# A decoder layer on one core: decay matrices scanned twice instead of stored, and the order of three pieces of work around them

## The edit

The scanned decays are no longer stored: the raw rows are loaded again in the later phase and scanned there a second time, in two halves of eight heads, with the diagonal betas (`DIH`) made anew by GpSimd; `bo_b` is moved because `DIH` lies over it. The reading of the diagonal blocks moves from sync's queue to ScalarE's, all but two blocks of the last batch. The transposes of the inverse's columns are put in groups: three between the convolutions, the rest behind them, with other PSUM banks. In the expert phase the first rows are split after six pieces of weights on ScalarE and three on VectorE; before, it was after eight on both.

```diff
...
         CN.append(place(cur, "CN1", [P, len(S2T), D]))
-        bo_b = place(cur, "bo_b", [T, D])
         nw_b = place(cur, "nw_b", [T, D])
         Wr = place(cur, "Wr", [P, KC, E])
+        bo_b = place(cur, "bo_b", [T, D])
+        DIH = at("DH", [T, H // 2, T], 229344 - size([T, H // 2, T]))
...
-        Ed = dram("Ed", [B, T, H, T])
         Bd = dram("Bd", [B, T, H * T])
...
+        def diagonal_blocks(eng, b, blocks):
+            for i, s0, w in blocks:
+                eng.dma_start(DG[b * H:(b + 1) * H, i, 0:w, 0:w], diag_block(b, i, s0, w)).then_inc(S("dg_in"), 16)
+
         block = stack.enter_context(nc.Block())
...
-            def diagonal_blocks(b, blocks):
-                sp.wait_ge(S(f"bd_out{b % 2}"), 16 * NB * (b // 2 + 1))
-                for i, s0, w in blocks:
-                    sp.dma_start(DG[b * H:(b + 1) * H, i, 0:w, 0:w], diag_block(b, i, s0, w)).then_inc(S("dg_in"), 16)
-
-            def decays_out(b):
-                sp.wait_ge(S("e_done"), b + 1)
-                sp.dma_start(Ed[b], EB[b % NE][:].rearrange("r (h t) -> r h t", h=H)).then_inc(S(f"ed_out{b % NE}"), 16)
-
-            for b in range(B):
-                if b + 1 < B:
-                    decays_out(b)
+            for b in range(B):
                 sp.wait_ge(S("bb_done"), b + 1)
-                if b + NE < B:
-                    sp.wait_ge(S(f"ed_out{b % NE}"), 16 * (b // NE + 1))
-                    decay_rows(b + NE)
                 for i, s0, w in BLK:
                     sp.dma_start(Bd[b, s0:s0 + w, H * s0:], BB[b % 2][s0:s0 + w, H * s0:]).then_inc(S(f"bd_out{b % 2}"), 16)
-                if b:
-                    diagonal_blocks(b - 1, BLK)
-            diagonal_blocks(B - 1, BLK[0:2])
-            decays_out(B - 1)
+                if b + NE < B:
+                    decay_rows(b + NE)
+            sp.wait_ge(S(f"bd_out{(B - 1) % 2}"), 16 * NB * B // 2)
+            diagonal_blocks(sp, B - 1, BLK[0:2])
             sp.wait_ge(S("dg_in"), 16 * NB * B)
...
             def decays(b):
-                sp.dma_start(EE[b % 2][:], Ed[b]).then_inc(S(f"ee_in{b % 2}"), 16)
+                sp.dma_start(EE[b % 2][:].rearrange("r h t -> r (h t)"), Ad[b].rearrange("h t -> (h t)").partition_broadcast(T)).then_inc(S(f"ee_in{b % 2}"), 16)
...
-            for n in range(NE):
-                sp.wait_ge(S(f"ed_out{n}"), 16 * len(range(n, B, NE)))
+            sp.wait_ge(S("bb_done"), B)
             sp.wait_ge(S("bd_out0"), 16 * NB * B // 2)
...
+            def beta_diagonals(b):
+                for half in (0, 1):
+                    if 2 * b + half:
+                        pool.wait_ge(S("scan_c"), 2 * b + half)
+                    heads = slice(H // 2 * half, H // 2 * (half + 1))
+                    pool.tensor_tensor(DIH[:], gtok[:, b, H:][:, heads].unsqueeze(2).broadcast_to([T, H // 2, T]),
+                                       ident[0:T, 0:T].unsqueeze(1).broadcast_to([T, H // 2, T]), ALU.mult).then_inc(S("dih_done"), 1)
+
+            pool.wait_ge(S("xb_done"), B)
+            beta_diagonals(0)
+            beta_diagonals(1)
             scaled_mask(0)
...
             pool.wait_ge(S("rows_zero"), 16 * ZPARTS)
+            beta_diagonals(2)
             for b in range(B):
...
                     scaled_mask(b + 2)
+                if b + 3 < B:
+                    beta_diagonals(b + 3)
             to_experts(B - 1)
...
-            def convolve(n, buf, banks):
-                for c in range(KC):
+            def convolve(n, buf, banks, chunks):
+                for c in chunks:
                     pe.wait_ge(S("cq_set" if n else "cw_set"), (c + 1) * TAPS)
...
-            convolve(0, PBv, PS[0:4])
-            convolve(1, PBq, PS[4:8])
+            def inverses_transposed(steps):
+                for n in steps:
+                    if n >= 2:
+                        pe.wait_ge(S("mt_ev"), n - 1)
+                    for s in range(4 * n, 4 * n + 4):
+                        if s < 32:
+                            pe.wait_ge(S("mi_col"), max(s, 1))
+                        else:
+                            pe.wait_ge(S("mi_tail"), s)
+                        last = pe.transpose(PS[n % 2][0:T, (s % 4) * P:(s % 4 + 1) * P], MI[:, s, :], ident[:])
+                    last.then_inc(S("mt_pe"), 1)
+
+            convolve(0, PBv, PS[0:4], range(KC))
+            convolve(1, PBq, PS[4:8], (0, 1))
             pe.wait_ge(S("cv_act"), 8)
+            inverses_transposed(range(0, 3))
+            convolve(1, PBq, PS[4:8], (2, 3))
             for b in range(B):
...
-            pe.wait_ge(S("cv_act"), 16)
-            for n in range(MT_STEPS):
-                if n >= 2:
-                    pe.wait_ge(S("mt_ev"), n - 1)
-                for s in range(4 * n, 4 * n + 4):
-                    if s < 32:
-                        pe.wait_ge(S("mi_col"), max(s, 1))
-                    else:
-                        pe.wait_ge(S("mi_tail"), s)
-                    last = pe.transpose(PS[4 + n % 2][0:T, (s % 4) * P:(s % 4 + 1) * P], MI[:, s, :], ident[:])
-                last.then_inc(S("mt_pe"), 1)
+            inverses_transposed(range(3, MT_STEPS))
             pe.wait_ge(S("mt_ev"), MT_STEPS)
...
                 pe.wait_ge(S("sq_sum"), KC - 1)
+                pe.wait_ge(S("cv_act"), 16)
                 for b in range(B):
...
-            def convolved(n, t, banks):
-                for c in range(KC):
+            def convolved(n, t, banks, chunks):
+                for c in chunks:
                     for hf in (0, 1):
...
             act.activation(k_nrm[:], k_sq[:], ACT.Sqrt).then_inc(S("kn_act"), 1)
-            values_and_queries(range(V_FIRST, 16))
+            done = V_FIRST
+            for b in range(B):
+                if b:
+                    act.wait_ge(S(f"bd_out{(b - 1) % 2}"), 16 * NB * ((b - 1) // 2 + 1))
+                    diagonal_blocks(act, b - 1, BLK)
+                upto = V_FIRST + (16 - V_FIRST) * (b + 1) // B
+                values_and_queries(range(done, upto))
+                done = upto
             act.wait_ge(S(f"bd_out{(B - 1) % 2}"), 16 * NB * B // 2)
-            i, s0, w = BLK[-1]
-            act.dma_start(DG[(B - 1) * H:, i, 0:w, 0:w], diag_block(B - 1, i, s0, w)).then_inc(S("dg_in"), 16)
+            diagonal_blocks(act, B - 1, BLK[2:])
             act.wait_ge(S("bd_out0"), 16 * NB * B // 2)
...
                     act.activation(tap_mats[1][c][:, j, :], ident[:], ACT.Copy, scale=w_conv[:, 1, c, j:j + 1]).then_inc(S("cq_set"), 1)
-            convolved(0, vT, PS[0:4])
-            convolved(1, qT, PS[4:8])
+            def inverses(steps):
+                for n in steps:
+                    act.wait_ge(S("mt_pe"), n + 1)
+                    act.activation(MT[:, :, 4 * n:4 * n + 4].rearrange("t b s -> t s b"),
+                                   PS[n % 2][0:T, :].rearrange("t (s b) -> t s b", s=4), ACT.Copy).then_inc(S("mt_ev"), 1)
+
+            convolved(0, vT, PS[0:4], range(KC))
+            convolved(1, qT, PS[4:8], (0, 1))
+            inverses(range(0, 3))
+            convolved(1, qT, PS[4:8], (2, 3))
             for b in range(B):
...
+            inverses(range(3, 6))
             for c in range(KC):
...
                 act.activation(SQq[:, c], qT[:, c], ACT.Square).then_inc(S("sq_act"), 1)
-            for n in range(NE):
-                act.wait_ge(S(f"ed_out{n}"), 16 * len(range(n, B, NE)))
-            for n in range(MT_STEPS):
-                act.wait_ge(S("mt_pe"), n + 1)
-                act.activation(MT[:, :, 4 * n:4 * n + 4].rearrange("t b s -> t s b"),
-                               PS[4 + n % 2][0:T, :].rearrange("t (s b) -> t s b", s=4), ACT.Copy).then_inc(S("mt_ev"), 1)
+            inverses(range(6, MT_STEPS))
...
             act.wait_ge(S("xy_done"), B)
-            for n in range(EARLY, 8):
+            for n in range(EARLY, SLOTS + 2):
                 weights_high(0, n)
             rows_high(1)
-            for n in range(8, PIECES):
+            for n in range(SLOTS + 2, PIECES):
                 weights_high(0, n)
...
+            dve.wait_ge(S("mi_tail"), LAST - 1)
             dve.wait_ge(S("sq_act"), KC)
...
             own(ts(al[:], al[:], -0.5, 2.0, ALU.max, ALU.min))
+            def rescanned(b):
+                dve.wait_ge(S(f"ee_in{b % 2}"), 16 * (b // 2 + 1))
+                for half in (0, 1):
+                    dve.wait_ge(S("dih_done"), 2 * b + half + 1)
+                    rows = EE[b % 2][:, H // 2 * half:H // 2 * (half + 1), :].rearrange("r h t -> r (h t)")
+                    dve.tensor_tensor_scan(rows, rows, DIH[:].rearrange("r h t -> r (h t)"), 0.0, ALU.mult, ALU.add).then_inc(S("scan_c"), 1)
+
             for t in range(B + 2):
...
                 if solving:
+                    if t == 0:
+                        rescanned(0)
                     dve.wait_ge(S("w_pe"), a + 1)
-                    dve.wait_ge(S(f"ee_in{a % 2}"), 16 * (a // 2 + 1))
```

(10 more changed lines are left out.)

## The program it belongs to

```python
q = l2norm(conv_silu(silu(x @ Wq.T + bq)))     # k alike; v without the norm
a = sigmoid(x @ Wa.T + ba); bgate = sigmoid(x @ Wb.T + bb)
def step(S, inp):
    qt, kt, vt, at, bt = inp
    Sk = einsum('bhde,bhe->bhd', S, kt)
    S_new = at * S - at * bt * outer(Sk, kt) + bt * outer(vt, kt)
    return S_new, einsum('bhd,bhde->bhe', qt, S_new)
x = x + scan(step, 0, ...) @ Wo.T + bo         # on layernorm(x)
x = x + softmax(layernorm(x) @ ctx.T * scale + mask * NEG) @ ctx
n = rmsnorm(layernorm(x)) * norm_weight
x = layernorm(x) + x + sum over the two experts of
    alpha * weight * (silu(n @ gate[e].T) * (n @ up[e].T)) @ down[e].T   # shortened
```

## Baseline

| what | value |
|---|---|
| median of 3 runs | 989.83 us (986.95 to 991.32) |
| the profiled execution, its time | 992.75 us |
| its span, granted TensorE clock | 991.1 us, 0.904 |
| TensorE busy | 859.6 us (87%) |
| VectorE busy | 516.7 us (52%) |
| ScalarE busy | 345.2 us (35%) |
| GpSimd busy | 254.8 us (26%) |
| chain that ended last | PE 59%, DVE 14%, DMA 13%, ACT 6%, issue 6% |
| of it, DMA of `Ed` | 3% on the page's list by line |

### Its profile

How to read it: one execution, slowest core, us unless ns; L and a number is a source line. 1 busy time by engine, 2 the same in 40 slices (tenths; PEclk the granted TensorE clock), 3 DMA queues, 4 the chain that set the end, 5 groups by cost and what they waited for, 6 DMA issues and landing times.

```text
span 991.1 us, 15168 instructions
## 1 busy us (share of the span) xinstructions
PE 859.6 (87%) x5664; PEld 660.4 (67%) x5664; DVE 516.7 (52%) x899; ACT 345.2 (35%) x560; POOL 254.8 (26%) x357
## 2 busy tenths in 40 slices
PE   5977569968899989998519899999999999999995
PEld 2544335555465455654318789989989899998984
DVE  4688547932244554545578762562464622247371
ACT  3341003351232323323447641451444411135351
POOL 0233506980012201221230421312212121121221
PEclk9999769955788897889659999999999999999998
DMA  6715689945254535634259881381382811128360
GB/s 197 259 42 146 148 186 292 300 134 164 78 170 124 168 127 166 183 106 145 80 193 300 308 287 43 99 291 43 95 287 89 280 63 34 32 69 277 99 206 20
DMA packets 84242, 156.82 MB, mean 158 GB/s; under 512 B 20606, under 2 KB 53374, under 8 KB 84186
## 3 DMA queue, kind: packets, MB, share of 16 engines
q1 hardware_dynamic: 76794, 140.95, 45.0%
q0 software_dynamic: 5936, 14.95, 4.9%
q10 hardware_dynamic: 1456, 0.18, 0.1%
HBM read 125.49 MB, written 33.45 MB: 160 GB/s over the span
## 4 chain that ended last, share of the span: by engine, by line
PE 59%; DVE 14%; DMA 13%; ACT 6%; issue 6%; SPq 1%; POOLq 0%; POOL 0%; DVEq 0%; ACTq 0%
PE PS L548 54%; DMA ST<-in_GU 6%; DMA Ed<-EB 3%; DVE GWL L1155 3%; ACT GWH L941 2%; DMA out<-YS,g_idx 1%; DVE kT L1078 1%; PE PS L804 1%; DMA XG<-XGd 1%; DVE EB L1071 1%; PE PS L735 1%; DVE BB L1105 1%; ACT TR L932 1%; DVE EE L1224 1%; DMA ST<-in_DN 1%
## 5 line engine op out<-in xcount | busy, mean ns | idle before, releaser
L548 PE MATMUL PS<-GWH,XTH 128*128 128x384 f32 (+1 forms) x576 | 189.9, 330 | 12.8 <-DVE XTL L1150 10.6
L548 PE MATMUL PS<-GWH,XTL 128*128 128x384 f32 (+1 forms) x576 | 186.2, 323 | 0.0
L548 PE MATMUL PS<-GWL,XTH 128*128 128x384 f32 (+1 forms) x576 | 185.8, 322 | 0.0
L548 PEld LDWEIGHTS PS<-GWH,XTH 128*128 128x128 f32 x576 | 109.3, 190 | 16.6 <-issue 16.2
L1155 DVE TENSOR_TENSOR GWL<-ST,GWH 128x1536 fp32r<-128x1536 f32 (+1 forms) x64 | 102.1, 1622 | 18.8 <-ACT GWH L941 18.6
L548 PEld LDWEIGHTS PS<-GWL,XTH 128*128 128x128 f32 x576 | 109.3, 190 | 0.4
L548 PEld LDWEIGHTS PS<-GWH,XTL 128*128 128x128 f32 x576 | 109.0, 189 | 0.0
L1279 DVE TENSOR_TENSOR HH<-HH,PS 128x384 f32<-128x384 f32 x72 | 37.3, 518 | 126.4 <-ACT HH L1002 125.8
L1002 ACT ACTIVATE HH<-PS 128x384 f32<-128x384 f32 x72 | 33.2, 462 | 184.8 <-PE PS L548 179.8
L941 ACT ACTIVATE GWH<-ST 128x1536 fp32r<-128x1536 f32 (+1 forms) x64 | 86.4, 1378 | 28.4 <-DMA ST<-in_GU 28.0
L538 POOL DMA_INDIRECT out<-YS,g_idx x18 | 28.3, 1574 | 242.2 <-DVE YS L1290 242.2
(11 more groups left out here) (220 smaller groups left out, 1403.3 us busy)
## 6 DMA issues: line engine op xcount, KB each, us to landing
ST<-in_GU SPq DMA_DIRECT2D x48, 768.0 KB, 6.7
ST<-in_DN SPq DMA_DIRECT2D x24, 768.0 KB, 6.0
XGd<-ZR SPq DMA_DIRECT2D x38, 390.0 KB, 10.8
CT<-in_ctxT SPq DMA_DIRECT2D x8, 1444.0 KB, 7.0
CN<-in_ctx SPq DMA_DIRECT2D x8, 1280.0 KB
ST<-in_GU SPq DMA_DIRECT2D x16, 512.0 KB, 5.2
EB<-Ad SPq DMA_DIRECT2D x8, 625.0 KB
Ed<-EB SPq DMA_DIRECT2D x8, 625.0 KB
```

Of the source, the lines that this page charges most:

```text
L548: return pe.matmul(o, l, r, start=start, stop=stop)
```

## Timing with the edit

Change in run time: -1.3%.

| | before | after |
|---|---|---|
| median | 988.93 us (4 runs, 986.95 to 991.32) | 977.43 us (4 runs, 974.77 to 980.42) |
| ratio of the times | | 0.9873, 95% interval 0.9833 to 0.9912 |
| span of the profiled execution, granted clock | 991.1 us, 0.904 | 978.8 us, 0.907 |

The change made the kernel faster by 11.5 us between the medians (1.3% by the ratio above), inside the predicted range, with little more than half of the predicted gain. The head of the page after: busy time, and the chain that ended last.

The account below looks back on a forecast made before the run. The prediction took stores of scanned rows in sync's queue to pace the loop before the cross attention. It summed 989.8 - 15 (first phase) - 8 (experts' start) + 3 (second scan) = 970 us, and expected 969 us, range 956 to 982.

Parts of the forecast that it names:

- a pace of about 13 us a batch: Loop before the cross attention: stores of scanned rows about 13 us apart pace it; without them 8 to 9 us a batch.
- the first phase would end 15 us earlier: First phase: 13 us from convolutions starting earlier plus about 2 us from moved transposes, counted as 15 us gained.
- The path behind the loop: After the coupling loop: the inversion starts 16 to 18 us earlier, the convolutions and what is merged with them only 13 us.
- The failed step: Start of the experts: TensorE's 10.62 us wait for the first rows shrinks as they precede late weights; 8 us gained.
- Transposes in groups: Tail of the first phase: moving transposes between the convolutions returns about 2 us.
- The second scan: Cross loop: about 5 us more VectorE work in each of eight batches, mostly in idle time; costs 3 us in all.
- The prediction's two figures: Cost of the second scan in the cross loop: at most 0.5 us a batch over eight batches, and 3 us in all.
- The strongest way to be slower: Cross loop: scans and products exposed in all eight batches, 51 us against 23 gained, near 1018 us; chance of slower 0.03.

## Review

### Why the prediction was right in direction and too large by eight microseconds

**The cause of the gain: loads in the first phase no longer wait behind stores.** In the kernel before, each batch's decay matrix was stored, and sync's queue held the load of a later batch back until that store had landed, with the issues for the diagonal blocks in the same queue. The prediction said that this set a pace of about 13 us a batch, that 8 to 9 us would remain, and that the first phase would end 15 us earlier. The chain of this loop (over the eight batches: scan, coupling products, sending them out) went from stores 11.4 to 14.0 us apart to loads 6.7 to 8.8 us apart, the loop from 70.1 to 56.7 us, and the first solving product's remainder came 15.9 us earlier (199.6 instead of 215.6); in four more profiles with the same first phase (one of them with the transposes in the old order) it came 18.8 to 20.0 us earlier. What the loop lost is VectorE's waiting ahead of its scans, 8.3 instead of 21.9 us. The path behind the loop was right too. The prediction let the inversion start 16 to 18 us earlier and the convolutions, on which the chain stands, only 13; they started 15.7 us (139.1 instead of 154.8) and 13.7 us earlier (127.2 instead of 140.9).

With only the blocks moved to another queue the loop took 62.2 us and the kernel 980.9 us. With the blocks put back and the rest of the change kept, the loop took 59.3 us and the kernel 980.2 us. Both parts act on one queue, and their effects on the loop overlap: 7.9 us for the blocks alone, 10.8 for the missing stores without them, 13.4 to 16.4 together.

**The failed step: 8 us at the start of the experts.** The prediction saw TensorE wait 10.62 us for the first rows, saw that the change splits these rows ahead of late weights, and counted most of the wait as gained. The wait shrank to 1.50 us and came back as 10.00 us after two chunks, because the first silu stands behind the split of the first expert's down weights in ScalarE's program. That silu came 23.5 us behind the routing table, 21.6 before the change and 21.0 with the rows late again: what it waits for had become 2 us later, not 8 us earlier. The prediction looked at one wait of one engine and not at what the engine needs next.

That second wait alone does not set the time either. With the first silu moved ahead of the down weights TensorE's pause of 10 us was gone, and the kernel took 977.8 us against 977.4. With the whole first tile ahead of the second expert's weights the sum that ends the first tile came 6.8 us earlier, that of the third tile 4.4 us later, and the kernel took 982.8 us. What sets the pace up to the second sum is the stream of weights through four slots: a piece lands, ScalarE and VectorE split it, the slot is free for the next load. The chain of waits alternates there between loads of 5 to 8 us and splits. TensorE's products also ran longer (31.8 us instead of 28.9 up to the first sum, at a granted clock of 0.78 instead of 0.82), but only 1.7 us of them stand on that chain, so the clock is not what made the first sum late. In no order that was tried did an early start of the first tile bring this stream forward; splitting the rows first delays it by about 2 us. Counted from the routing table, the third sum came at 98.2 us before and 100.9 us after, and with the rows late again in the changed kernel at 99.2 us, with a time of 974.9 us. So the term of -8 us measured about +2 (+2.7 in the one pair of profiles). The total times do not resolve these 2 us; the traces do. From 485 to 592 us the changed kernel's chain stands for 31% on the loads and 23% on the splits; which of them, or the single buffer of the down weights, would have to become faster was not tried.

**Transposes in groups: 2 us were expected, none can be shown.** With all groups put back behind the convolutions the kernel took 976.7 us, and the tail from the last column to the first remainder 12.1 us against 13.1. From the start of the convolutions to the first remainder the kernel before took 74.7 us and the changed one 72.5, which looks like the forecast and is chance: with the old order of the transposes that stretch took 71.6 us in the changed kernel and 72.3 in the kernel before with the blocks moved, against 70.5 to 72.7 in the profiles with groups. The profile before had a granted clock of 0.87 there, all others 0.92 to 0.95. ScalarE and TensorE were the busy chain there, so another order of the same work saved nothing that the profiles resolve.

**The second scan: 3 us were expected, and the price is too small to be resolved.** From the first remainder to the routing table the trace shows 290.8 us against 289.7. Five profiles with the second scan took 287.5 to 290.9 us there, and another one without it 288.1. (The prediction's two figures do not agree with each other: 0.5 us in each of eight batches is 4 us, not 3.) Two half scans and GpSimd's product between them last 5.3 us in each step, where VectorE waited 4.7 to 8.8 us before. In five of the seven steps that scan, the residual add behind still waits for TensorE, by 0.49 to 3.71 us. The strongest way to be slower, all scans exposed in every batch, did not occur.

The sum with the measured terms: -15.9 for the first phase, +1.1 for the cross loop, +2.7 for the start of the experts and -0.2 behind it give the 12.3 us by which the span fell. With +2.7 in place of -8 the prediction's own sum would be 980.5 us, 3 us above the measured median. The time lies inside the range because the range reached 13 us above the forecast, not because that term was right.

### What to carry to other kernels

A store whose landing gates the next load in the same queue is worth recomputing, if the recomputation fits where the engine already waits; the test is whether the instruction behind it is still released by another engine. A wait that a reordering removes is a gain only if the engine's next inputs also come earlier: follow the list of each feeding engine up to the stream that ends last, here the weights, and not the first product. Two changes to one queue are not added up; undo each alone, and try the cheaper one first: moving the blocks to another queue, which adds no work, took the kernel from 989.1 to 980.9 us by itself.

### What the runs showed of the hardware

VectorE and GpSimd slowed each other. In the kernel before, VectorE's three sums of squares ran ahead of GpSimd's eight bias adds, beside GpSimd's last column products; in the changed one VectorE waits for GpSimd's columns first, and the sums and the bias adds run at the same time. The groups of both engines, before and then after (busy us, mean ns):

```profile
L1128 DVE TENSOR_TENSOR SQq<-SQq 128x800 f32<-128x800 f32 x3 | 3.4, 1136 | 0.1
...
L470 POOL TENSOR_TENSOR X<-X,bo_b 100x512 f32<-100x512 f32 x8 | 9.8, 1256 | 0.1
```

```profile
L1147 DVE TENSOR_TENSOR SQq<-SQq 128x800 f32<-128x800 f32 x3 | 6.0, 1996 | 5.3 <-ACT SQq L938 5.2
...
L459 POOL TENSOR_TENSOR X<-X,bo_b 100x512 f32<-100x512 f32 x8 | 12.1, 1544 | 0.1
```

The same instructions take 1,996 instead of 1,136 ns on VectorE and 1,544 instead of 1,256 ns on GpSimd, 2.6 and 2.3 us in all. In the kernel before, the loss fell on the column products: the one of 128x128 (`TT`) took 1.02 us beside the sums and 0.40 us in the changed kernel. Neither the sums nor the bias adds were on the path that ended last. The Trainium skill, page "SBUF — State Buffer", section "SBUF: two separate sides", says that a VectorE operation with two SBUF inputs and a GpSimd operation that reads SBUF contend for one shared pair of ports, and that whichever starts first holds it for its whole instruction while the other is blocked. The trace agrees that such operations lose time when they meet, here both of them (1,136 to 1,996 ns and 1,256 to 1,544 ns); it does not show which one held the ports when.

TensorE's clock fell in the pause that the change made (timeline of TensorE after, ahead of the pause of 10.00 us and behind it):

```profile
504.42 0.33 PE L551 MATMUL PS<-GWH,XTH 128*128 128x384 f32 x1
504.59 0.33 PE L551 MATMUL PS<-GWL,XTH 128*128 128x384 f32 x1
...
516.12 0.52 PE L551 MATMUL PS<-GWL,XTH 128*128 128x384 f32 x1
516.44 0.52 PE L551 MATMUL PS<-GWH,XTL 128*128 128x384 f32 x1
```

Products of 384 columns start 0.17 us apart ahead of the pause and 0.32 us apart behind it. The granted clock is 1.00 from 499.7 to 505.1 us, where TensorE was busy throughout, and 0.50 from 515.1 to 520.2 us, behind the 10 us in which it did nothing: the upper of the two levels, 2.4 GHz, and then the lower, 1.2 GHz.
